# One fused transformer block on one core: the start of the attention in another order

### What does this kernel compute?

```python
h = gamma * rmsnorm(x) + beta                 # gamma, beta: from the conditioning vector
q, k, v = split(h @ W_q.T), split(h @ W_k.T), split(h @ W_v.T)   # 16 heads of 16
attn = softmax(scale * einsum('bnqd,bnkd->bnqk', q, k))
x = x + alpha * (einsum('bnqk,bnkd->bnqd', attn, v) @ W_o.T)
...                                           # SwiGLU, layer norm
def weight_quant(w):                          # third layer, on up_w and down_w
    scale = 1.0 / clip(mean(abs(w)), 1e-05)
    return clip(round(w * scale), -1.0, 1.0) / scale
...                                           # fourth layer: a small adapter, its weights from h_lang
```

### What does the change do?

- The second chunk's load no longer waits for the first on SP, the warming matmuls (`keep_busy`) are half as wide and one more runs ahead of the first statistic, and DVE inverts chunk 1's root ahead of `full_h(0)`.
- The first four projections are q0, k0, k1, q1 in that order (the digit is the chunk). Row 0 waits for three of them in the stack; the fourth is waited for by unit 1.
- Projections 4 to 7 go from their place ahead of the rows into `prefill`, so that it has 32 halves to place in 27 items: one behind each of the first 16, then as many as it takes to end together. Their low parts are made by POOL from an ACT copy, as those of 8 to 15 are.
- The norms of chunks 2 and 3 are made beside: their statistics between the v projections, `scaled1` on DVE behind rows 1 and 2.
- `down` is loaded behind `load_neg(0)`, summed behind the last row, and rounded by POOL behind `generate_weights`.
- On SP, `load_group` for the next pieces of `hyp_w` stands ahead of `load_neg` instead of behind it.

```diff
-        jobs = ([("q", c, m) for c in (0, 1) for m in (0, 2)]
+        jobs = ([("q", 0, 0), ("q", 0, 2), ("q", 1, 2), ("q", 1, 0)]
...
-        JOB_BANK = (6, 7, 0, 1, 2, 3, 6, 7, 0, 1, 2, 3) + 3 * (0, 1, 2, 3)
+        JOB_BANK = (6, 7, 2, 3, 0, 1, 0, 1) + 4 * (0, 1, 2, 3)
...
+            if n < 12:
+                return xn1_done, n - 7
+            before = jobs[n - 4]
...
+            return qk_copied, q_jobs.index(before) - 3
...
-                sp.wait_ge(x_loaded[0], 16)
                 load_x(1)
...
-                sp.dma_start(down[:], down_in).then_inc(down_loaded, 16)
+                sp.dma_start(wo_raw[:], wo_in).then_inc(wo_loaded, 16)
                 for n in range(12):
                     store_parts(n)
...
                 sp.wait_ge(neg_loaded, 32)
+                sp.dma_start(down[:], down_in).then_inc(down_loaded, 16)
...
+                    for n in range(HGROUPS - 2):
+                        if HYP_HOST[n] == u + 1:
+                            load_group(n + 2)
                     if u + 1 < UNITS:
                         load_neg(u + 1)
...
                         if HYP_HOST[n] == u + 1:
-                            if n + 2 < HGROUPS:
-                                load_group(n + 2)
                             store_group(n)
...
-                for n in range(8, 16):
+                for n in range(4, 16):
                     low_of_qk(n)
+                    if n == 9:
+                        pool.wait_ge(w_hi_done, 3)
+                        nc.gpsimd.tensor_tensor(wo_lo[:], wo_raw[:], wo_hi[:].bitcast(F32),
+                                                ALU.subtract).then_inc(w_lo_done, 1)
                     if n == 8:
                         for m in range(4, 8):
                             pool.wait_ge(qk_kept(m), PARTS_INC)
...
                 generate_weights()
+                make_ternary()
...
                 def copy_of_qk(n):
-                    if n >= 10:
-                        act.wait_ge(qk_lo, n - 1)
+                    if n >= 6:
+                        act.wait_ge(*lo_made(n - 2))
...
+                for c in (2, 3):
+                    high_of_h(c)
+                    full_h(c)
+                    for n in range(2 * c, 2 * c + 2):
+                        high_of_qk(n)
+                        copy_of_qk(n)
...
+                        if n in (1, 2):
+                            scaled1(n + 1)
...
+                sum_down()
                 for st in steps[:EARLY]:
+                    take(st)
+                    if st == ("N1", 0):
+                        mean_down()
...
-                            pe.wait_ge(first_loaded, 16 * 24)
+                            pe.wait_ge(first_loaded, 16 * 18)
...
-                            pe.wait_ge(xn1_done, NCH)
-                            pe.wait_ge(tern_step, 1)
+                            pe.wait_ge(xn1_done, 2)
+                            pe.wait_ge(cv_done, 1)
...
-                        for project, n, part in between[:1]:
+                        take = -(-len(between) // (len(items_now) - at)) if at >= UROWS else 1
+                        for project, n, part in between[:take]:
                             project(n, part)
-                        between = between[1:]
+                        between = between[take:]
...
-                keep_busy(3)
+                keep_busy(4)
                 statistic1(0)
+                keep_busy(1)
...
-                for n in range(5, 8):
-                    project_qk(n)
-                pe.wait_ge(wsum_done, 1)
-                pe.wait_ge(xn1_done, NCH)
-                nc.tensor.matmul(ps[:, WSUM_BANK, 0:1], mean_w[:], wmean[:, 0:1], start=True,
-                                 stop=True).then_inc(wsum_ready, 1)
-                prefill(plan[0], [(project_qk, n, part) for n in range(8, 16) for part in range(2)]
+                prefill(plan[0], [(project_qk, n, part) for n in range(4, 16) for part in range(2)]
...
+                    if g == rows_end + 1:
+                        pe.wait_ge(wsum_done, 1)
+                        nc.tensor.matmul(ps[:, WSUM_BANK, 0:1], mean_w[:], wmean[:, 0:1],
+                                         start=True, stop=True).then_inc(wsum_ready, 1)
```

More of the change, by code:

```diff
@@ L418, in job_free @@
         def job_free(n):
[L420 removed]
+            if n in (0, 2, 3):
                 return None
@@ L423, in job_free, with lo_made @@
                 return pre_done, 1
-            if n < 4:
-                return std1_done, n - 1
-            before = jobs[n - 6] if n < 12 else jobs[n - 4]
+            if n < 6:
+                return std1_done, n - 3
+            if n < 10:
+                return v_copied, n - 5
+            if n < 12:
+                return xn1_done, n - 7
+            before = jobs[n - 4]
             if before[0] == "v":
                 return v_copied, v_jobs.index(before) + 1
-            if before[1] < 2:
-                return qk_lo, q_jobs.index(before) + 1
-            return qk_copied, q_jobs.index(before) - 7
+            return qk_copied, q_jobs.index(before) - 3
+        def lo_made(n):
+            return (qk_lo_first, n + 1) if n < 4 else (qk_lo_rest, n - 3)
         items = max_items()
@@ L559, in first_stack @@
                                     qk_sb[32 * t:32 * t + 32, n, part].bitcast(F32)).then_inc(
-                                    first_loaded, 16)
+                                    second_loaded if n == 3 else first_loaded, 16)
                 def store_parts(n):
@@ L565, in store_parts @@
                     row = ((c // 2) * NQ + (m % 2) * 2) * 2 * HD
-                    for part, made in ((0, qk_hi), (1, qk_lo)):
-                        sp.wait_ge(made, n + 1)
+                    for part, made in ((0, (qk_hi, n + 1)), (1, lo_made(n))):
+                        sp.wait_ge(*made)
                         sp.dma_start(d_qk[m // 2, part, row:row + 4 * HD, c % 2],
@@ L1454, in _ @@
                 low_of_h(1)
-                for n in range(2):
-                    low_of_qk(n)
-                inverse_root1(2)
-                for n in range(2, 4):
+                for n in range(4):
                     low_of_qk(n)
@@ L1462, in _ @@
                                       ps[:, COND_BANK, 0:6 * KD * B]).then_inc(cv_done, 1)
[L1463 removed]
+                inverse_root1(2)
                 inverse_root1(3)
[L1465 to L1476 removed]
                 dve.wait_ge(neg_zeroed, 1)
@@ L1486, in _ @@
                         turned_out(n, item[1])
+                sum_down()
                 for st in steps[:EARLY]:
-                    if st[0] == "N3" and not st[1]:
-                        take(st)
+                    take(st)
+                    if st == ("N1", 0):
+                        mean_down()
+                    elif st == ("N3", 0):
                         invert(QUADS - 2)
-                    else:
-                        take(st)
                 dve.wait_ge(vec_step, 3 + 3 * KD)
@@ L1575, in max_row @@
                         if u == 0 and row == 0:
-                            pe.wait_ge(first_loaded, 16 * 24)
+                            pe.wait_ge(first_loaded, 16 * 18)
+                        elif u == 1 and row == 0:
+                            pe.wait_ge(second_loaded, 16 * 6)
                         elif u and c == 0 and row == 0:
@@ L1675, in prefill @@
                 def prefill(items_now, between):
-                    for item in items_now:
+                    for at, item in enumerate(items_now):
                         if item[0] == "turn":
```

123 lines of the change are left out of this document (56 added, 67 removed).

### What does the profiler show before the change?

The page is one execution under the profiler, slowest core; times in us unless marked ns, Lnnn a source line. Parts: engine busy times, 40 slices in busy tenths (PEclk is TensorE's granted clock), DMA queues, the critical chain, the costliest instruction groups (busy, mean ns, idle before and its releaser), DMA issues.

```text
span 849.9 us, 11154 instructions
## 1 busy us (share of the span) xinstructions
PE 771.3 (91%) x3946; PEld 438.2 (52%) x3946; DVE 566.5 (67%) x658; ACT 501.2 (59%) x844; POOL 139.5 (16%) x120
## 2 busy tenths in 40 slices
PE   7979999999999989999999979899999799877985
PEld 4834643333333333333344326687776476665763
DVE  3344447888788767878898232747568756878773
ACT  3522237777777766777777683536556555556461
POOL 3252551011102011000002304720210001001010
PEclk9965558999999987999999997999999999989996
DMA  6477145226273640527104111410000000000001
GB/s 176 100 260 137 68 87 143 69 89 132 84 203 91 138 150 24 123 65 184 23 10 119 24 48 45 124 51 1 1 1 0 2 1 0 25 2 0 25 1 49
DMA packets 41958, 61.09 MB, mean 72 GB/s; under 512 B 23344, under 2 KB 25520, under 8 KB 38384
## 3 DMA queue, kind: packets, MB, share of 16 engines
q1 hardware_dynamic: 41904, 60.39, 26.7%
HBM read 43.20 MB, written 15.34 MB: 69 GB/s over the span
## 4 chain that ended last, share of the span: by engine, by line
PE 69%; DVE 14%; ACT 7%; issue 4%; DMA 4%; SPq 2%; POOL 0%; ACTq 0%; DVEq 0%; POOLq 0%
PE ps L1627 14%; PE ps L1643 12%; PE ps L1588 9%; PE ps L340 8%; PE ps L342 8%; PE ps L341 7%; DVE neg_max L1252 3%; DMA hyp_w<-in_hyp 2%; DVE std L1329 2%; PE ps L1607 2%; ACT probs L1007 1%; DVE amax L1399 1%; PE ps L1511 1%; ACT hyp_sb L1021 1%; DVE ht L1413 1%
## 5 line engine op out<-in xcount | busy, mean ns | idle before, releaser
L1252 DVE TENSOR_REDUCE neg_max<-ps 128x1 f32<-128x1024 f32 x256 | 303.8, 1221 | 104.2 <-PE ps L1588 104.0
L1007 ACT ACTIVATE probs<-ps 128x512 f32<-128x512 f32 x512 | 267.8, 605 | 99.6 <-PE ps L1627 99.6
L1627 PE MATMUL ps<-q_st,k_st 50*128 50x512 f32 x384 | 151.1, 470 | 5.9 <-ACT probs L1007 5.1
L1588 PE MATMUL ps<-k_st,q_st 48*128 48x512 f32 x384 | 141.5, 487 | 8.9 <-ACT hyp_sb L1021 7.1
L1643 PE MATMUL ps<-probs,v_aug 128*17 128x512 f32 x1024 | 140.1, 620 | 0.7 <-ACT probs L1007 0.7
L1627 PEld LDWEIGHTS ps<-q_st,k_st 50*128 50x128 f32 x384 | 68.1, 194 | 118.6 <-ACT probs L1007 97.7
L1588 PEld LDWEIGHTS ps<-k_st,q_st 48*128 48x128 f32 x384 | 64.6, 210 | 33.6 <-DVE neg_max L1252 17.6
L340 PE MATMUL ps<-up_hi,n_hi 128*128 128x512 f32 x128 | 55.7, 435 | 4.1 <-DVE ht L1389 4.1
L340 PE MATMUL ps<-n_hi,ffn_hi 128*128 128x512 f32 x128 | 55.5, 433 | 0.8 <-issue 0.8
L1367 DVE TENSOR_TENSOR gf<-act_sb,ps 128x512 f32<-128x512 f32 x32 | 21.9, 685 | 44.6 <-ACT act_sb L1094 44.4
L341 PE MATMUL ps<-up_hi,n_lo 128*128 128x512 f32 x128 | 51.5, 402 | 0.0
(11 more groups left out here) (191 smaller groups left out, 1194.7 us busy)
## 6 DMA issues: line engine op xcount, KB each, us to landing
hyp_w<-in_hyp SPq DMA_DIRECT2D x16, 1024.0 KB, 6.0
d_qk<-qk_sb SPq DMA_DIRECT2D x24, 256.0 KB, 5.0
q_st<-d_qk SPq DMA_DIRECT2D x30, 128.0 KB, 5.5
k_st<-d_qk SPq DMA_DIRECT2D x30, 128.0 KB, 7.2
unit_raw<-in_ffn SPq DMA_DIRECT2D x8, 384.0 KB, 7.0
x_t<-in_x SPq DMA_DIRECT2D x4, 512.0 KB, 5.0
d_qk<-qk_more SPq DMA_DIRECT2D x8, 256.0 KB, 4.1
d_o<-av_sb SPq DMA_DIRECT2D x64, 32.0 KB
```

Of the source, the lines that this page charges most:

```text
L1007: nc.scalar.activation(probs[:, score_slot(m)], ps[:, ST_BANK + m % 3, :], ACT.Exp, scale=SCALE).then_inc(exp_done, 1)
L1252: nc.vector.tensor_reduce(neg_max[:, u % 2, col:col + 1], ps[:, bank:bank + 2, :].rearrange("p h x -> p (h x)"), axis=AX.X, op=ALU.max, ne ...
L1588: last = nc.tensor.matmul(ps[:, MAX_BANK + 2 * (n % 2) + half, :], q_st[slot][to, at:at + P], k_st[slot][to, (2 * half + p) * CH:(2 * half ...
L1627: nc.tensor.matmul(ps[:, ST_BANK + m % 3, :], k_st[slot][to, key:key + P], q_st[slot][to, at:at + CH], start=True, stop=True).then_inc(st_ ...
```

### What were the times without the change?

| what | value |
|---|---|
| median of three runs | 854.47 us (853.25 to 854.56) |
| profiled execution, its own time | 851.67 us |
| its span | 849.9 us |
| PE busy | 771.3 us (91%), 3946 matmuls |
| DVE busy | 566.5 us (67%) |
| ACT busy | 501.2 us (59%) |
| POOL busy | 139.5 us (16%) |
| longest chain, shares | PE 69%, DVE 14%, ACT 7%, issue 4%, DMA 4% |

### Faster or slower?

The edit saved 3.7% of the run time.

The changed kernel takes 823.46 us (median of four, 816.85 to 826.73) where the kernel before takes 854.01: a ratio of 0.9633, with an interval of 0.9572 to 0.9695. The forecast was 822.6. The profiled execution took 826.73 us, the longest of the four, with a span of 824.9. Six more executions, made later beside the experiments, gave a median of 825.62 us, where the kernel before had 851.92 (ratio 0.9695, 0.9651 to 0.974); the profiled one among those took 819.67. The gain is thus 30.6 us in the first set and 26.3 in the second. Single executions of the changed kernel spread over some ten us in both sets (816.85 to 826.73, 819.67 to 828.54); the kernel before spread over 1.3 us in the first set and over ten in the second (848.03 to 857.73). Two profiles of the changed kernel show where its times part.

What follows compares the result with a forecast made beforehand. The prediction took PE at half clock to bound the prefill. Terms −25.3 (first score), −6.9 (hyp_w) and +0.3 (tail) sum to −31.9, from 854.47 to 822.6 us; range 807 to 833, chance 0.78.

Steps and rivals of the forecast that it cites:

- What bounds the prefill: Prefill, 50.00 to 114.30: PE busy for 64.26 of 64.30 us at PEclk 0.50, so PE at half clock is the bound.
- The start: Up to the first row: 4.4 us gone (0 to 5.7), fourth projection done at 21.0, first row at 33.2 instead of 50.04.
- Full clock in the prefill: Rows start at full clock: row 0.58 us, half projection 0.79; PE reaches v5 at about 66, then empty about 10 us.
- The chain to group 1: POOL's low parts, last store (2.6 us) and ones (3.65) let group 1's load go 26.7 us after the first row, at 59.9.
- The store and v5: Store of n = 9 lands at 75.4, v5 starts at 76.5, then 15.2 us at 0.50: first score 91.7, −25.3 us.
- The clock behind it: After the first score: the clock comes back about 16 us later, as before, so no term in the sum.
- hyp_w: Attention unit of 29.92 us: loading the piece ahead of the maxima removes PE's 2.29 us wait; unit takes 23.04, −6.9 us.
- The tail: Work on `down` behind the last row: DVE's reduction and POOL's three passes fit inside existing waits; PE's sum matmul costs +0.3 us.
- the early clock: Rival: clock comes back at once after the wait ahead of v5; first score 83.2, time 809.5 us; chance 0.12.
- The low clock at the first row: Rival: clock already low from the first row; first score 113.7, time 844.6 us; chance 0.13.
- The slower side: Rival: clock doesn't come back in the attention, each us at 0.50 costing 0.287; low until 280 gives 872 us; chance 0.06.
- everything on PE is 17 us earlier, and this load only 1.9: Prefill, group 1's load on SP: issued at 59.9 instead of 61.8, while PE's work comes 17 us earlier.

Runs made afterwards that it cites:

- before_kept_busy: The kernel before with only five warming matmuls added on PE ahead of the sum of the down weights, nothing moved: 832.75 us, ratio 0.977.

### Why the prediction came out, step by step

- **What bounds the prefill.** PE at half clock, as predicted, though the prediction reads the other engines one column off: in 50.00 to 114.30 the 35.80 us are PE's weight loads, DVE is busy for 28.89, ACT for 12.14 and POOL for 31.58. None comes near 64.30, so the bound stands.
- **The start.** Forecast 4.4 us, the fourth projection done at 21.0; it was at 22.34 in the first profile and at 20.96 in the second. The first row, forecast 33.2, came at 35.88 and at 32.99. So the second execution follows the sum to 0.2 us; the first had lost 1.4 us by the fourth projection, for which no cause is shown, and lost the rest at the low clock between 25 and 30 us.
- **Full clock in the prefill.** Right in kind: 1.00 from 33 to 72. The size was off. I halved the durations at low clock, 0.58 and 0.79, which makes 1.37 us from row to row; it was 38.99 − 37.43 = 1.56. So PE reached v5 at 72.4, not 66 (2.7 of the 6.4 us by the late first row), and was empty for 6.6 us, not 10. The end did not move with it, since PE's arrival isn't what sets it.
- **The chain to group 1.** Forecast 26.7 us behind the first row; 62.95 − 35.88 = 27.1. Two of its terms were off and nearly cancel: POOL had made the fourth low part after 19.7 us, not 20.4, and the last store landed 3.5 us later, not 2.6.
- **The store and v5.** The store landed at 69.64 + 8.20 = 77.8 (forecast 75.4, late by the late first row), v5 began at 79.05 (76.5; 76.23 in the second profile), and from there to the first score were 94.26 − 79.05 = 15.2 us, as forecast, at 0.50. First score 94.26 and 91.44; forecast 91.7.
- **The clock behind it.** This step missed. I kept 16 us from the first score until the clock is back; it was back by 105, some 11 us. At 0.287 a us that is 1.5 us in favour of the change. (The 0.83 that the prediction reads as the mean clock of 132.00 to 134.00 is the busy time of the weight loads; the clock of that row is 0.79, which still puts its return at about 132.8, 16 us behind the first score.)
- **hyp_w.** The unit goes from 29.92 to 23.00 us in both profiles, the 6.9 of the sum. But it was sized from one trace of the kernel before; by all of them the term is 2.2 to 6.9, as told above, so that it came out at its upper end is in part luck.
- **The tail.** Hidden: from the last unit's sums (at 512.29 in the kernel before, by the same view) to the end are 851.67 − 512.29 = 339.4 us before and 826.73 − 488.28 = 338.5 after. That `o_lo` takes 4 us more beside POOL was not in the sum, and costs nothing, as DVE waits for PE behind it.

The sum of the first profile: unit 0's sums come at 121.14 instead of 145.25, 24.1 us earlier, the unit of `hyp_w` saves 6.9, the last two lose 7.3, the rest gains 1.2: 24.9, which is 851.67 − 826.73. The forecast of 31.9 had no term for the last units. The medians give 854.01 − 823.46 = 30.6 in the first set and 26.3 in the second. That the first median lies within 1 us of the forecast is in part luck, as single executions spread over ten.

Of the rivals, the early clock fell: 25 us at 0.50 with 24.69 of them busy. Here the Trainium skill ("TensorE: Matmul & The Clock Gate", section "Why this matters for your kernels") advises against long idle gaps between bursts of matmuls. The trace agrees where PE's 4.92 us ahead of the rows were filled: `before_kept_busy` gains 20 us by 4.45 us of filling. That steady work brings the clock back at once, these runs don't show: the 24.69 busy us at 0.50 speak against it. The low clock at the first row fell for the change, but it is what befell the sum moved alone, in its profile, 0.50 from 52 on. The slower side has one of its signs, a clock near 0.50 in a unit beyond the first: 0.53 from 438 to 452 in the first profile, where the last two units lose 7.3 us. It did not last, and no run came out slower than the kernel before.

One thing the prediction argued too simply: "everything on PE is 17 us earlier, and this load only 1.9" made the load of group 1 look like the price of the new order, 17 us to be had by moving it. Moved alone, it won nothing, as the second maxima were next in the same queue. Both together are worth 16 us.

### What carries over to other kernels?

A stretch that is busy throughout may be bound by the clock and not by its work: look at what TensorE did just ahead of the fall, and try a few matmuls without use in that hole before moving anything. When a stage is brought forward, follow each queue one transfer further than the wait that is removed, since here the next small load behind large ones took the gain. And where a clock falls in some executions behind a hole that it passes in others, a profile is one draw: compare two of the same kernel before reading sizes of a few us from one.

### What did the runs show that I had not expected?

A hole of 0.73 us was followed by 39 us at 0.50, with PE busy for all of them, while one of 1.27 us was passed at 1.00. For the same place in the same kernel it differs from one execution to the next: the holes of 1.28 and 1.27 us in the last unit but one were followed by 0.53 and by 1.00. An 8 KB load took 12.99 us behind some 4 MB of other transfers. And DVE's subtraction of two operands in SBUF took 5.21 us beside POOL's pass over `down`, against 1.23 alone; in all seven traces with that pass beside it, it took 5.2 to 5.5 us, and in the four without, 1.23. For that the Trainium skill ("SBUF — State Buffer", section "Who interferes with whom") has the rule that such an instruction contends with one of GpSimd that reads SBUF; the trace agrees, 4 us for one instruction here.
